# Issuing weight pair loads ahead of row loads, and all gathers of the first expert at once

**Profiler page.** How to read it: one execution, slowest core, us unless ns; L and a number is a source line. 1 busy time by engine, 2 the same in 40 slices (tenths; PEclk the granted TensorE clock), 3 DMA queues, 4 the chain that set the end, 5 groups by cost and what they waited for, 6 DMA issues and landing times.

```text
span 2481.9 us, 42589 instructions
## 1 busy us (share of the span) xinstructions
PE 2222.7 (90%) x12247; PEld 1900.5 (77%) x12247; DVE 1415.7 (57%) x3429; ACT 1251.4 (50%) x2349; POOL 416.6 (17%) x375
## 2 busy tenths in 40 slices
PE   5999999999999706998998998999899899889897
PEld 5999998999999605776776776777677677678776
DVE  3455555454554376657647557648557557657554
ACT  3656565555566304455445445446446446446443
POOL 2123222322231100012003003003003003002102
PEclk8899999999999757999999999999999999999999
DMA  4344444334443111234235235125225225224314
GB/s 148 91 134 115 116 124 119 109 109 113 131 115 94 53 51 41 71 104 102 73 92 115 68 90 117 60 90 116 69 84 121 74 73 125 69 85 115 73 64 98
DMA packets 147745, 236.28 MB, mean 95 GB/s; under 512 B 21312, under 2 KB 54224, under 8 KB 147536
## 3 DMA queue, kind: packets, MB, share of 16 engines
q1 hardware_dynamic: 132880, 199.50, 27.6%
q0 software_dynamic: 14656, 34.37, 7.4%
HBM read 149.77 MB, written 33.69 MB: 74 GB/s over the span
## 4 chain that ended last, share of the span: by engine, by line
PE 31%; DVE 10%; DMA 9%; issue 7%; ACT 2%; DVEq 1%; SPq 1%; POOL 0%; ACTq 0%; POOLq 0%
PE bank L1693 18%; PE bank L1683 12%; DMA w_raw<-in_L_ffn_W 9%; DVE h_second L1525 3%; DVE h_lo L1501 2%; DVE w_lo L1493 2%; DVE h_first L1525 1%; ACT h_first L1333 1%; DVE w_sums L1470 1%; PE bank L1658 1%; ACT h_hi L1310 1%; DVE w_lo L1486 1%; SPq L874 1%; ACT w_hi L1299 0%; DVE x_lo L1432 0%
## 5 line engine op out<-in xcount | busy, mean ns | idle before, releaser
L1683 PE MATMUL bank<-x_hi,w_hi 128*128 128x512 f32 x896 | 368.0, 411 | 124.6 <-DVE h_second L1525 117.9
L1693 PE MATMUL bank<-w_hi,h_hi 128*128 128x512 f32 x1024 | 407.1, 398 | 1.8 <-DVE w_lo L1493 1.7
L1693 PE MATMUL bank<-w_lo,h_hi 128*128 128x512 f32 x1024 | 403.8, 394 | 0.0
L1693 PE MATMUL bank<-w_hi,h_lo 128*128 128x512 f32 x1024 | 403.4, 394 | 0.0
L1683 PE MATMUL bank<-x_lo,w_hi 128*128 128x512 f32 x896 | 355.9, 397 | 0.0
L1683 PE MATMUL bank<-x_hi,w_lo 128*128 128x512 f32 x896 | 355.7, 397 | 0.0
L1683 PEld LDWEIGHTS bank<-x_hi,w_hi 128*128 128x128 f32 x896 | 172.5, 193 | 189.8 <-DVE h_second L1525 146.0
L499 DVE CUSTOM_DVE_ANT_0 E<-bank,mask 128x128 f32<-128x128 f32 (+1 forms) x512 | 162.6, 354 | 236.9 <-PE bank L658 234.5
L473 ACT ACTIVATE ET<-bank 128x384 f32<-128x384 f32 x256 | 124.5, 486 | 213.3 <-PE bank L667 213.0
L1693 PEld LDWEIGHTS bank<-w_hi,h_hi 128*128 128x128 f32 x1024 | 195.7, 191 | 44.9 <-issue 2.4
L1693 PEld LDWEIGHTS bank<-w_hi,h_lo 128*128 128x128 f32 x1024 | 195.2, 191 | 41.6
(11 more groups left out here) (226 smaller groups left out, 4813.4 us busy)
## 6 DMA issues: line engine op xcount, KB each, us to landing
w_raw<-in_L_ffn_W SPq DMA_DIRECT2D x256, 256.0 KB, 2.7
w_raw<-in_L_ffn_W SPq DMA_DIRECT2D x64, 512.0 KB, 3.9
K_stacked<-KT_hi SPq DMA_DIRECT2D x256, 64.0 KB, 2.2
Q_stacked<-QT_hi SPq DMA_DIRECT2D x256, 64.0 KB, 2.0
token_rows<-rows SPq DMA_DIRECT2D x16, 520.0 KB, 3.2
xin<-in_x SPq DMA_DIRECT2D x16, 512.0 KB, 3.5
cin<-in_ctx SPq DMA_DIRECT2D x16, 512.0 KB, 4.7
K_stacked<-KT_lo SPq DMA_DIRECT2D x128, 64.0 KB, 2.0
```

Of the source, the lines that this page charges most:

```text
L1683: ins = pe.matmul(ACC[at][:, :], l[:, k, :], r[:, x, k, :], start=(at in OPEN and i == 0), stop=(i == 5), skip_group_check=True)
L1693: return pe.matmul((R, Q)[th][t][:, :], x[s % RING][:, cols], w[s % RING][:, :], start=(m == 0 and n == 0), stop=(m == HB - 1 and n == 2))
```

**Old kernel.**

| | before |
| --- | --- |
| median of three runs, us | 2482.22 (2478.5 to 2491.49) |
| the profiled execution, us | 2483.98 |
| its span, us | 2481.9 |
| TensorE (PE) busy, us | 2222.7 (90%) |
| VectorE (DVE) busy, us | 1415.7 (57%) |
| ScalarE (ACT) busy, us | 1251.4 (50%) |
| GpSimd (POOL) busy, us | 416.6 (17%) |

**Computes.**

```python
x = x + tanh(g_xattn) * attention(layernorm(x), ctx)
xt = layernorm(x).reshape(4096, 512)
scores = softmax(xt @ Wr)
G, idx = top_k(scores.T, 1024)                 # (8, 1024)
h = gelu(einsum("ekd,edh->ekh", xt[idx], W1) + b1)       # W1: 8 x 512 x 2048
X_e = einsum("ekh,ehd->ekd", h, W2) + b2                 # W2: 8 x 2048 x 512
x = x + tanh(g_ffn) * zeros.at[idx].add(G[..., None] * X_e)
```

**Patch.** SyncE loads pair p+2 at the head of the round of pair p, ahead of the rows. For the first expert both token halves are gathered with no wait between them, the second into `spare`, which is a view of the unused `h_second`. The split of the first weight pair is put ahead of the work on the first tokens, on ScalarE and VectorE. The gate of the second half is read into `gate_next` and copied into place later, with its semaphore split in two.

```diff
+        spare = h_second[:].rearrange("p a b -> p (a b)")[:, 0:STILES * ROW].rearrange("p (t r) -> p t r", t=STILES)
+        gate_next = sb("gate_next", [P, STILES])
...
-        gate_ready = sem("gate_set")
+        gate_read, gate_set = sem("gate_read"), sem("gate_set")
+        spare_in = sem("spare_in")
...
+        def landed_rows(f, th):
+
+            if isinstance(f, int) and f == 0:
+                return 16 * STILES
+            return 16 * (8 * f + STILES * th)
...
                 for p in range(PAIRS):
+                    if p + 2 < PAIRS or not last:
+                        sp.wait_ge(w1_ready, PAIRS * e + p + 1)
+                        sp.sem_inc(passed)
+                        load_pair(sp, a, raw1, w1_in, e + (p + 2) // PAIRS, (p + 2) % PAIRS)
                     for s in (2 * p, 2 * p + 1):
                         sp.wait_ge(w2_ready, STEPS * e + s + 1)
                         sp.sem_inc(passed)
                         load_rows(sp, a, raw2, w2_in, e, s + 2)
-                    if p + 2 < PAIRS or not last:
-                        sp.wait_ge(w1_ready, PAIRS * e + p + 1)
-                        sp.sem_inc(passed)
-                        load_pair(sp, a, raw1, w1_in, e + (p + 2) // PAIRS, (p + 2) % PAIRS)
...
+                to, landed = (spare, spare_in) if isinstance(f, int) and f == 0 and th == 1 else (xg, xg_in)
...
             gather(0, 0)
-            pool.wait_ge(x_turned, 4)
-            pool.wait_ge(gate_ready, 1)
             gather(0, 1)
...
+            w1_high(0, 0, 0)
+            w1_high(0, 0, 1)
             for k in range(KB):
                 x_copy(0, 0, k)
             x_high(0, B11, 0, 0)
             x_high(0, B21, 1, 0)
-            w1_high(0, 0, 0)
-            w1_high(0, 0, 1)
...
+            def gates_second(e):
+
+                dve.wait_ge(gate_read, 2 * e + 2)
+                dve.wait_ge(y_scaled, 8 * e + 8)
+                dve.wait_ge(y_out, 8 * e + 8)
+                dve.sem_inc(passed)
+                dve.tensor_copy(gate[1][:], gate_next[:]).then_inc(gate_set, 1)
...
             w1_sum(0, 0)
+            w1_low(0, 0, 0)
+            w1_low(0, 0, 1)
             gates_of(0, 0)
             x_low(0, B11, 0, 0)
             x_low(0, B21, 1, 0)
-            w1_low(0, 0, 0)
-            w1_low(0, 0, 1)
+            gates_of(0, 1)
...
                     if p == 0:
-                        gates_of(e, 1)
+                        gates_second(e)
...
                     if r == 13:
+                        gates_of(e + 1, 1)
                         x_sum(e + 1, T3)
```

More of the change, by code:

```diff
@@ L1208, in gather @@
                 pool.sem_inc(passed)
+                to, landed = (spare, spare_in) if isinstance(f, int) and f == 0 and th == 1 else (xg, xg_in)
                 for t in range(STILES):
                     pool.indirect_dma_start(
-                        out=xg[:, t, :], out_offset=None, in_=rows_dram[:, :],
-                        in_offset=bass.IndirectOffsetOnAxis(ap=picks_in[th][:, t:t + 1], axis=0)).then_inc(xg_in, 16)
+                        out=to[:, t, :], out_offset=None, in_=rows_dram[:, :],
+                        in_offset=bass.IndirectOffsetOnAxis(ap=picks_in[th][:, t:t + 1], axis=0)).then_inc(landed, 16)
             def scatter(e, th):
@@ L1238, in expert @@
                     pool.wait_ge(x_turned, 8 * (e + 1))
-                    pool.wait_ge(gate_ready, 2 * e + 2)
+                    pool.wait_ge(gate_read, 2 * e + 2)
                     pool.sem_inc(passed)
@@ L1242, in expert @@
                     pool.wait_ge(x_turned, 8 * (e + 1) + 4)
-                    pool.wait_ge(gate_ready, 2 * (e + 1) + 1)
+                    pool.wait_ge(gate_read, 2 * (e + 1) + 1)
                     pool.sem_inc(passed)
@@ L1341, in y_scale @@
                 act.wait_ge(y_clear, 2 * e + th + 1)
-                act.wait_ge(gate_ready, 2 * e + th + 1)
+                act.wait_ge(gate_set if th else gate_read, e + 1 if th else 2 * e + 1)
                 act.sem_inc(passed)
@@ L1419, in gates_of @@
             def gates_of(f, th):
-                dve.wait_ge(xg_in, 16 * (8 * f + STILES * (th + 1)))
-                dve.wait_ge(y_scaled, 8 * f + STILES * (th + 1))
-                dve.wait_ge(y_out, 8 * f + STILES * (th + 1))
-                dve.sem_inc(passed)
-                dve.tensor_scalar(gate[th][:, :, None], xg[:, :, bass.ds(f + D, 1)], tanh_g[:, 1:2], None,
-                                  ALU.mult).then_inc(gate_ready, 1)
+                first_rows = isinstance(f, int) and f == 0 and th == 1
+                if first_rows:
+                    dve.wait_ge(spare_in, 16 * STILES)
+                else:
+                    dve.wait_ge(xg_in, landed_rows(f, th))
+                if th == 0:
+                    dve.wait_ge(y_scaled, 8 * f + STILES)
+                    dve.wait_ge(y_out, 8 * f + STILES)
+                elif not isinstance(f, int) or f > 0:
+                    dve.wait_ge(gate_set, f)
+                dve.sem_inc(passed)
+                rows_in = spare if first_rows else xg
+                column_in = rows_in[:, :, D:D + 1] if first_rows else rows_in[:, :, bass.ds(f + D, 1)]
+                dve.tensor_scalar((gate[0] if th == 0 else gate_next)[:, :, None], column_in, tanh_g[:, 1:2],
+                                  None, ALU.mult).then_inc(gate_read, 1)
+            def gates_second(e):
[4 more added lines that the diff above has]
+                dve.tensor_copy(gate[1][:], gate_next[:]).then_inc(gate_set, 1)
             def x_low(f, q, kh, th):
@@ L1649, in turn_tokens @@
             def turn_tokens(f, th, k):
-                if k == 0:
-                    pe.wait_ge(xg_in, 16 * (8 * f + STILES * (th + 1)))
+                first_rows = isinstance(f, int) and f == 0 and th == 1
+                if k == 0 and first_rows:
+                    pe.wait_ge(spare_in, 16 * STILES)
+                elif k == 0:
+                    pe.wait_ge(xg_in, landed_rows(f, th))
                 if th == 1:
@@ L1657, in turn_tokens @@
                 for t in range(STILES):
-                    ins = pe.transpose(R[k][:, t * P:(t + 1) * P], xg[:, t, k * P:(k + 1) * P], ident[:])
+                    ins = pe.transpose(R[k][:, t * P:(t + 1) * P],
+                                       (spare if first_rows else xg)[:, t, k * P:(k + 1) * P], ident[:])
                 ins.then_inc(x_turned, 1)
```

**Estimate beforehand.** TensorE's waits for VectorE's sums behind late weight pair loads were taken to bound the expert loop. Gains of 84 (waits), 8 (clock) and 7 us (start), 99 less some 5 for new waits, gave 2388 us, range 2368 to 2414.

**Outcome.** Change in run time: -5.8%.

The changed kernel takes 2341.77 us (median of four runs, 2329.72 to 2345.22) against 2481.13 us before (median of four): ratio 0.942, 95% interval 0.938 to 0.947, or 139.4 us less. The forecast was 2388 us, range 2368 to 2414. The profiled execution took 2345.22 us, its span 2343.1 us.

A forecast was written before the change was run, and what follows sets the result against it.

The forecast's parts named there:

- this wait bounds the loop: Expert loop: the late pair's transfer and VectorE's four sums stand ahead of h_second; TensorE waited 117.9 us, 14.7 per expert.
- about 15 us were forecast: Weight pair loads: issued one round of row loads earlier, about 15 us, against a transfer of 3 to 6 us.
- What stays: First pair of each expert: no layer 2 work covers its sums, so 4 of 14.7 us per expert remain.
- the clock: Matmuls after waits in the experts: shorter waits give back perhaps 1 us per expert, 8 us in all, uncertain.
- the first pair's own gaps: First pair of each expert: its remaining gaps make the 8 us gain from the clock uncertain.
- A round of 16.06 us: Expert loop: 16.06 us between first sums, against 15.0 us of matmuls for a weight pair after the first.
- The deduction for new waits: Between VectorE, ScalarE and TensorE: some 5 us taken off the gain for new waits.
- The start: First gathers: issued at once, the second half lands about 7 us earlier and its chain to the first product follows.
- The feared loss: DMA queue: the earlier 512 KB pair delays row blocks, w_hi and w_lo come late, about 2500 us; slower given 0.02.
- 84 + 8 + 7: Whole kernel: 84 us from waits in eight experts, 8 from the clock, 7 at the start; sum 99 us.

**Why the prediction had the direction right and the size wrong.**

**The main cause is the lead of the weight pair's load.** SyncE issues loads in program order with its waits between them, and the load of each 512 KB weight pair stood behind the waits of two row loads, although its buffer was no longer needed (in the third expert it was last read at 1361.32 us and the load issued at 1373.00). With the new order of the loads alone in the kernel before the time was 2339.8 us; with only the old order back in the changed kernel it was 2475.5 us; before and after it was 2481.13 and 2341.77 us. That this wait bounds the loop, by way of VectorE's sums ahead of the sum that frees TensorE's bank, was forecast and holds: VectorE waited 256.5 us for pairs before, and in the trace after no such wait is left. Two loads of the third expert are issued there 10.4 and 14.3 us ahead of the sums that read them (about 15 us were forecast), and loads take 3.4 to 6.2 us to land. That VectorE's fixed order passes the lateness on to TensorE is read from the trace and the program; putting the freeing sum ahead of the pair's sums instead was not tried. The Trainium skill's page "DMA: Bandwidth & Descriptors", section "Rules for kernel authors", has the rule to issue a transfer early and wait for it late; the traces agree, with 117.9 us of TensorE's waits going to 15.3 us.

**What stays was set too high.** The forecast was 2388 us, within 2368 to 2414; measured were 2341.77 us. It kept 4 us of TensorE's 14.7 us of waits per expert, for the first pair, which has no layer 2 work beside it. The trace after shows 15.3 us over the eight experts, 1.9 us each. They stand in the first pair's round, as forecast, where TensorE was idle 2.4 us per expert before and 2.0 us after; from the second to the seventh round TensorE has no idle time left (at most 0.03 us on average). So the mechanism held and its size was off: the waits gave 102.6 us and not 84.

**The matmuls' busy time, mostly the clock, was the term that was mis-sized most.** The forecast took 1 us per expert, 8 us in all, for the clock. Measured, TensorE was busy 36.8 us less with the same matmuls, 4.6 us per expert. Counted in the timelines, 140 matmuls of the experts took 0.57 us or more before, at or near half the clock, and 13 after. Each such matmul costs 0.20 us (starts 0.43 instead of 0.23 us apart), so an estimate of the clock's part is 127 x 0.20 = 25 us. The other 11 us or so would fit the matmuls just behind a wait: at the full clock six of them took 1.65 instead of 1.36 us, and 49 of the 69 waits are gone. That was not tried by itself. Two lines of the chain before, second expert:

```profile
1169.68 2.92 PE bank L1683 x6
...
1221.00 1.65 PE bank L1683 x6
```

The forecast read the clock from six matmuls in 2.43 us, 1.07 us too long. The six just ahead of them in the chain, the first line here, took 2.92 us, so the twelve lost 2.6 us in this expert. A round is the time from the first product of one weight pair to that of the next. The clock fell in the second round of every expert (16.18 us busy before, 14.03 after, at 0.84 to 0.92 and then 1.00), in the seventh of four (16.15 and 14.93 us on average) and in the fifth of two (15.94 and 15.27 us). The forecast thought the first pair's own gaps, which remain, might keep the clock down. They don't: gaps of 0.6 to 1.0 us within the first pair's work (third expert) stay, and there the clock is 1.00 in the seven experts after the first, before and after the change. With only the third weight pair of each expert (pair 2) loaded late the clock fell to 0.84 or 0.85 in the second round of every expert, and with every pair but that one late it stayed at 1.00 there. The Trainium skill's page "TensorE: Matmul & The Clock Gate", section "HAM oscillation — how this bites in real kernels", describes a loop that waits for a DMA in each pass and starts each pass at the lower clock; the trace with that one pair late agrees, at 2.93 us for six matmuls instead of 1.36 us.

**One round stood for all.** A round of 16.06 us with a transfer of 3.44 us was read as the example, about 1 us above the 15.0 us of work. The sum of the forecast didn't use it, as it went by the total of the waits, but it hid where the losses lie. The rounds' means were 21.6, 16.2, 16.3, 17.7, 16.3 and 18.9 us for the second to seventh, so it stands for three of the six. By the trace, the second is the longest because TensorE has no layer 2 work beside the first pair. In the third expert VectorE idled 5.76 us for the load in the second round and 5.59 us in the third, much the same; but TensorE had work for 1.3 us after the load was issued in the second and for 5.5 us in the third, and so waited 5.91 and 1.48 us. The fifth and seventh rounds have company on the DMA engines: in the third expert a pair's load took 3.9 to 4.6 us from issue to landing with only a row load (256 KB) just ahead of it, 5.1 us in the round that also loads the bias (256 KB) and 5.6 us beside the gathers for the next expert. That the company lengthens the load is read from the trace before and wasn't tried by itself. The Trainium skill's page "DMA: Bandwidth & Descriptors", section "Issuing engines are not separate DMA queues", says that transfers of different issuing engines share the same 16 DMA engines and interleave; the 5.6 us agree with it.

**The deduction for new waits was about right.** 5 us were taken off for new waits between TensorE, VectorE and ScalarE; the experts have some 3.6 us of new idle time (the waits for the sum that frees TensorE's bank fell by 102.6 us, all idle time by 99.0). It is spread over small waits: those for the low parts of weights (w_lo) went from 1.7 to 2.4 us, of tokens (x_lo) from 6.1 to 6.8 us, and one of 1.3 us for ScalarE's scaling of the output is new. The rounds of layer 1 after the second take 14.9 to 15.5 us, against 15.0 us of matmul work for the two layers and a little more where the tokens of the next expert are placed.

**The start was sized right, but hides.** 7 us were forecast for gathering both halves at once: 6.9 us in the traces, and 5.7 us in the times when the changed kernel keeps the old load order (ratio to before 0.9975, interval 0.9953 to 0.9998). On top of the new order it can't be seen in the times: 2339.8 us without it and 2341.77 us with it.

**The feared loss didn't come.** It was feared that the earlier pair would delay the row loads behind it, to about 2500 us. They were not delayed to any cost: with the new order alone the time was 2339.8 us, and the rest of layer 2 after the last pair, which only rows feed, keeps its length (69.47 us before, 69.53 us after).

Worked out from the measured terms, 102.6 us of waits, 36.8 us of busy time and 6.9 us at the start are 146.3 us, where 84 + 8 + 7 were forecast; the 3.6 us of new idle time and the 3.9 us longer attention of that execution leave the 138.8 us between the spans.

**What to carry to other kernels.**

Where one engine issues several streams of loads in program order with a wait before each, look for a load whose buffer is free long before its turn, and put it ahead of the waits of the other stream. When a load's wait shows up as idle time of TensorE, price it as the wait plus, where the granted clock falls behind it, the matmuls that follow at the lower clock, and read it round by round: here one ordinary round hid that one round in seven gave 7.5 of the 17 us won per expert. A change that takes such a wait away gives both parts back at once.

**What the runs showed of the hardware.**

A wait in TensorE's work can cost more than its length: with one load late in each expert the idle time rose by 41.1 us and the busy time of the same matmuls by 17.5 us. Waits of about 3 us didn't act alike. In the kernel before, the matmuls after a wait of 2.76 us started at half the clock, and those after one of 3.50 us at the full clock, both in the seventh round of an expert:

```profile
2021.76 0.79 PE L1683 MATMUL bank<-x_hi,w_hi 128*128 128x512 f32 x1 [2.76 <-DVE h_second L1525]
2022.35 0.63 PE L1683 MATMUL bank<-x_lo,w_hi 128*128 128x512 f32 x1
```

```profile
1067.11 0.50 PE L1683 MATMUL bank<-x_hi,w_hi 128*128 128x512 f32 x1 [3.50 <-DVE h_second L1525]
1067.44 0.39 PE L1683 MATMUL bank<-x_lo,w_hi 128*128 128x512 f32 x1
```

What decides between them stays open.
